# An attention and mixture-of-experts block: the first attention's convolutions, value tile and GpSimd additions in another order

## What was changed

- PE projects tile 3 before the convolution of tile 0. The key convolution (tile 2) is split in three taps and six, with the relative products of heads 0 to 7 between them. The centring and variance of the other tiles, and the relative products of heads 8 to 11, come later.
- The second key step in the lists of ScalarE and VectorE is tile 2 instead of tile 1; VectorE alternates taps of tiles 3 and 1, and then 3 and 4. The affine step of tile 1 goes from VectorE to ScalarE. Tiles 1 and 3 exchange positions in the PSUM banks (tile 1 in bank 4, tile 2 in 3, tile 3 in 2).
- The value tile is normalised, transposed and split after the first scores; tile 4's variance too.
- GpSimd and VectorE wait for each half of the tokens' bias by itself. GpSimd's addition for `xb` waits until VectorE has spread the reciprocal sums of heads 4 to 7 (`rrep_done` 4).

```diff
@@ -192,7 +192,7 @@
         def halves(b, n):
             return bank[b][:, 0:2 * n].rearrange("p (a n) -> p a n", a=2)
 
-        TILE_BANK = [1, 2, 3, 4, 5]
+        TILE_BANK = [1, 4, 3, 2, 5]
         SCORE_BANK, PT_BANK, O0_BANK = [3, 4, 5], [6, 7], [1, 2, 1]
         ROW_PLACE = [bank[b][:, TOK:2 * TOK] for b in (1, 2, 2)]
         PROJ_BANK = [0, 5]
@@ -225,7 +225,7 @@
             "eps_set vpad_zeroed v1p_zeroed pads_zeroed wlow_zeroed taps_built kscale_done parity_done rcbm_done wpos8_done wpos_built xb_done x1b_done "
             "gn_stats gn_aggr gn_steps gn_grp gn_log gn_rstd gn_xn "
             "qkv_done padded conv_acc1 conv_acc3 conv_acc4 centred squared var_done log_done rstd_done nrm_done q_done k_done qsel_ps ksel_ps qhi_done qparts_done khi_done klo_done v_done "
-            "vT_done vhi_done vlo_done u_ps u_act u_dve rel_out0 rel_out1 rel_out2 rel_out3 rel_in0 rel_in1 bias_done score_done nscore_done p_done pT_ps pThi_done pT_done o_done "
+            "vT_done vhi_done vlo_done u_ps u_act u_dve rel_out0 rel_out1 rel_out2 rel_out3 rel_in0 rel_in1 rel_in2 rel_in3 bias_done score_done nscore_done p_done pT_ps pThi_done pT_done o_done "
             "rrec_done rrep_done rrow_ps rrow_done oT_done proj_done x1_done "
             "ln_stats ln_aggr ln_log ln_rstd ln_xn rest_twice lxT_ps lxT_done lxTA_done "
             "q1_ps k1_ps v1_ps qtile_done qblk_done qpos_done k1_done v1hi_done v1lo_done rf_ps rfeat_done rfhi_done rflo_done rfloD_done band_done rcor_ps rcor_done score1_done nmax1_done p1_done "
@@ -262,7 +262,7 @@
                     by_col = bass.AP(rel_d[g].tensor, at + (NREL + IMG - 1) * n,
                                      [[IMG * RELTOK[g], rows_per_tile], [RELTOK[g] - n, IMG], [1, IMG * n]])
                     for a, src in enumerate((by_row, by_col)):
-                        sp.dma_start(relt[g][:, it, a, :, :].rearrange("p k h -> p (k h)"), src).then_inc(S[f"rel_in{g}"], 16)
+                        sp.dma_start(relt[g][:, it, a, :, :].rearrange("p k h -> p (k h)"), src).then_inc(S[f"rel_in{2 * g + it}"], 16)
                 if g == 0:
                     sp.wait_ge(S["qkv_done"], len(QKV_ORDER))
                     for quad, at in enumerate((0, 64 * 2 * CH, CH)):
@@ -332,11 +332,11 @@
 
             for h in range(HEADS0):
                 g, hh = divmod(h, G0)
-                if hh == 0:
-                    pool.wait_ge(S[f"rel_in{g}"], 16 * 2 * TT)
                 if h >= 2:
                     pool.wait_ge(S["nscore_done"], TT * (h - 1))
                 for it in range(TT):
+                    if hh == 0:
+                        pool.wait_ge(S[f"rel_in{2 * g + it}"], 32)
                     rh = relt[g][:, it, 0, :, hh].unsqueeze(2).broadcast_to([128, IMG, IMG])
                     rw = relt[g][:, it, 1, :, hh].unsqueeze(1).broadcast_to([128, IMG, IMG])
                     pool.tensor_tensor(bias0[:, h % 2, it, :].rearrange("p (a b) -> p a b", a=IMG), rh, rw,
@@ -344,6 +344,7 @@
 
             pool.wait_ge(ld["xtok"], 16)
             pool.wait_ge(ld["rows"], 16)
+            pool.wait_ge(S["rrep_done"], 4)
             bproj = rows[:, R_BPROJ:R_BPROJ + CH].unsqueeze(1).broadcast_to([128, TT, CH])
             pool.tensor_tensor(xb[:, :, :], xtok[:, :, :], bproj, ALU.add).then_inc(S["xb_done"], 1)
 
@@ -440,21 +441,6 @@
 
             act.wait_ge(S["pads_zeroed"], 5)
             act.wait_ge(ld["cols"], 16)
-            to_image(0, 0)
-            to_image(1, 1)
-            square(0, 0)
-            to_image(2, 3)
-            deviation(0, 0)
-            square(1, 1)
-            to_image(3, 2)
-            deviation(1, 1)
-            rel_products(0)
-            to_image(4, 4)
-            square(2, 2)
-            square(3, 3)
-            deviation(2, 2)
-            deviation(3, 3)
-
             def high_queries(t):
                 act.wait_ge(S["qsel_ps"], t + 1)
                 act.activation(qparts[t], QSEL[t], ACT.Copy).then_inc(S["qhi_done"], 1)
@@ -463,13 +449,24 @@
                 act.wait_ge(S["ksel_ps"], t + 1)
                 act.activation(khigh[t], KSEL[t], ACT.Copy).then_inc(S["khi_done"], 1)
 
+            to_image(0, 0)
+            to_image(1, 1)
+            to_image(2, 3)
+            square(0, 0)
+            to_image(3, 2)
+            deviation(0, 0)
+            to_image(4, 4)
+            rel_products(0)
+            square(1, 2)
+            square(2, 1)
+            deviation(1, 2)
             high_queries(0)
-            rel_products(1)
+            deviation(2, 1)
+            square(3, 3)
             high_keys(0)
-            act.wait_ge(S["ksel_ps"], 2)
-            high_queries(1)
-            high_keys(1)
-            square(4, 4)
+            act.wait_ge(S["nrm_done"], 3)
+            act.activation(q1v1[:, :], nrm[1][:, :], ACT.Identity, scale=conv_col(1, 10), bias=conv_col(1, 11)).then_inc(S["q_done"], 1)
+            deviation(3, 3)
             def high_values():
                 act.wait_ge(S["vT_done"], 1)
                 act.wait_ge(S["vpad_zeroed"], 1)
@@ -507,7 +504,12 @@
                 if h >= 1:
                     high_transposed0(h - 1)
                 if h == 0:
+                    rel_products(1)
+                    high_keys(1)
+                    high_queries(1)
+                if h == 1:
                     high_values()
+                    square(4, 4)
                 if h in (6, 10):
                     sum_rows(h // 4 - 1)
             high_transposed0(HEADS0 - 1)
@@ -694,30 +696,24 @@
                 src = bank[U_BANK[1]][:, 0:n] if g == 0 else bank[U_BANK[2]][:, TOK:TOK + n]
                 dve.tensor_copy(urel[g][:, 1, :], src).then_inc(S["u_dve"], 1)
 
-            for tap in range(9):
+            for tap in range(3):
                 convolve(1, tap)
-            for tap in range(2):
+            for tap in range(6):
                 convolve(3, tap)
+                convolve(1, tap + 3)
             normalise(0, 0, 0)
             affine(q0, 0, "q_done")
-            for tap in range(2, 5):
-                convolve(3, tap)
+            for tap in range(3):
+                convolve(3, tap + 6)
+                convolve(4, tap)
             rel_products(0)
-            for tap in range(5, 9):
-                convolve(3, tap)
-                convolve(4, tap - 5)
-            normalise(1, 1, 1)
-            affine(q1v1, 1, "q_done")
-            for tap in range(4, 7):
+            for tap in range(3, 9):
                 convolve(4, tap)
-            normalise(2, 2, 2)
+            normalise(1, 1, 2)
             keys(0, 2)
-            convolve(4, 7)
             low_queries(0)
-            convolve(4, 8)
+            normalise(2, 2, 1)
             low_keys(0)
-            normalise(3, 3, 3)
-            affine(v0, 3, "v_done")
 
 
             def low_transposed0(h):
@@ -744,10 +740,10 @@
 
             def negated_scores(h):
                 dve.wait_ge(S["score_done"], h + 1)
-                dve.wait_ge(S["bias_done"], TT * (h + 1))
                 if h >= 2:
                     dve.wait_ge(S["p_done"], TT * (h - 1))
                 for it in range(TT):
+                    dve.wait_ge(S["bias_done"], TT * h + it + 1)
                     dve.tensor_tensor_reduce(out=nscore[:, h % 2, it, :], in0=halves(SCORE_BANK[h % 2], TOK)[:, it, :],
                                              in1=bias0[:, h % 2, it, :], scale=-1.0, scalar=3.0e38, op0=ALU.add, op1=ALU.min,
                                              accum_out=nmax0[:, h, it:it + 1]).then_inc(S["nscore_done"], 1)
@@ -773,7 +769,10 @@
                 if h >= 1:
                     low_transposed0(h - 1)
                 if h == 0:
+                    normalise(3, 3, 3)
+                    affine(v0, 3, "v_done")
                     rel_products(1)
+                if h == 2:
                     low_values()
 
                 if h == 1:
@@ -1060,28 +1059,28 @@
 
             project(0)
             project(1)
+            project(3)
             convolve(0, range(9)).then_inc(S["centred"], 1)
-            project(3)
+            project(2)
             variance(0, 0)
+            project(4)
+            convolve(1, range(3))
+            rel_products(0)
+            convolve(1, range(3, 9)).then_inc(S["centred"], 1)
             centred(1)
-            project(2)
-            variance(1, 1)
-            project(4)
-            rel_products(0)
-            convolve(1, range(9)).then_inc(S["centred"], 1)
-            centred(3)
-            variance(2, 2)
-            variance(3, 3)
-            rel_products(1)
+            variance(1, 2)
             pe.wait_ge(S["u_dve"], 1)
             for t in range(2):
                 select(t, q0, QSEL[t], "qsel_ps")
-
-            pe.wait_ge(S["u_act"], 1)
-            keep_warm(1, ident, cst0[:, 0:TOK], 6)
+            variance(2, 1)
+            centred(3)
+            centred(4)
             pe.wait_ge(S["k_done"], 1)
             for t in range(2):
```

(27 more changed lines are left out.)

## What the kernel has to compute

```
x = x + conv_attention(group_norm(x))      # x: 16 x 16 tokens, 192 channels; the part that the change touches
t = x as 256 tokens; t = t + attention1(ln(t)); t = t + moe(ln(t))     # 8 experts, top 2

qkv = x @ w_qkv.T + b_qkv                  # 12 heads of 16 channels
q, k, v = layer_norm(dwconv3x3(q|k|v)) * g + b     # each channel 3x3 over the image, norm within a head
attn  = (q * 16**-0.5) @ k.T
attn += (q * 16**-0.5) . Rh  (per key row)  +  (q * 16**-0.5) . Rw  (per key column)
o = softmax(attn) @ v + q
return o @ w_proj.T + b_proj
```

## Baseline

| | |
|---|---|
| median of 3 runs | 162.66 us (162.6 to 163.75) |
| profiled execution: its time, its span | 162.1 us, 160.3 us |
| busy, share of the span: PE, DVE, ACT, POOL | 94%, 69%, 56%, 56% |
| chain that ended last: PE, POOL, ACT, DVE | 79%, 6%, 5%, 4% |
| the GpSimd bias additions (L342), 24 | 18.6 us busy, 802 ns each |

### One profiled run, no edit

How to read it: one execution, slowest core, us unless ns; L and a number is a source line. 1 busy time by engine, 2 the same in 40 slices (tenths; PEclk the granted TensorE clock), 3 DMA queues, 4 the chain that set the end, 5 groups by cost and what they waited for, 6 DMA issues and landing times.

```text
span 160.3 us, 2907 instructions
## 1 busy us (share of the span) xinstructions
PE 151.3 (94%) x1005; PEld 129.1 (81%) x1005; DVE 109.9 (69%) x286; ACT 90.1 (56%) x219; POOL 89.1 (56%) x113
## 2 busy tenths in 40 slices
PE   7699999999998689899999999999999999999993
PEld 5378485577687478549997987999999999999993
DVE  0637798689989765493788255484299897687852
ACT  3122527399687567496899614475067757572400
POOL 8599911698579500819977790009708787750000
PEclk9999999999999999999999999999999999999999
DMA  5970032214910000360000350054518878500001
GB/s 165 291 220 0 2 127 73 94 66 105 307 43 4 0 0 0 101 250 0 0 2 4 109 236 0 4 150 196 196 25 286 225 233 271 152 0 2 4 0 49
DMA packets 6548, 16.01 MB, mean 100 GB/s; under 512 B 1374, under 2 KB 3846, under 8 KB 6534
## 3 DMA queue, kind: packets, MB, share of 16 engines
q1 hardware_dynamic: 6246, 15.37, 30.1%
q10 hardware_dynamic: 288, 0.45, 0.8%
HBM read 14.81 MB, written 0.96 MB: 98 GB/s over the span
## 4 chain that ended last, share of the span: by engine, by line
PE 79%; POOL 6%; ACT 5%; DVE 4%; DMA 3%; issue 1%; ACTq 0%; POOLq 0%
PE bank L1380 18%; PE bank L1405 11%; PE bank L990 5%; PE bank L1026 5%; PE bank L1406 5%; POOL attn L342 4%; DMA cols<-in_cols 3%; PE bank L1235 3%; PE bank L1301 2%; POOL tapw L311 2%; PE bank L1016 2%; PE bank L1132 2%; PE bank L1308 2%; PE bank L1099 2%; PE bank L1011 2%; ACT parts L568 2%
## 5 line engine op out<-in xcount | busy, mean ns | idle before, releaser
L360 POOL TENSOR_TENSOR wsplit<-wraw,wsplit 128x768 fp32r<-128x768 f32 (+3 forms) x20 | 38.0, 1921 | 32.2 <-DVE tokw L953 12.0
L1380 PE MATMUL bank<-xparts,wsplit 128*128 128x256 f32 x240 | 30.6, 285 | 0.1
L1380 PEld LDWEIGHTS bank<-xparts,wsplit 128*128 128x128 f32 x240 | 29.3, 191 | 0.7 <-issue 0.4
L434 ACT ACTIVATE wsplit<-wraw 128x1536 fp32r<-128x1536 f32 (+1 forms) x16 | 20.8, 1327 | 9.5 <-DMA wraw<-in_wexp 5.1
L1405 PE MATMUL bank<-wsplit,parts 128*128 128x384 f32 x90 | 26.1, 359 | 0.0
L342 POOL TENSOR_TENSOR attn<-relt 128x256 f32<-128x256 f32 x24 | 18.6, 802 | 12.3 <-DMA relt<-rel_products 7.0
L1406 PE MATMUL bank<-wsplit,parts 128*128 128x192 f32 x90 | 22.5, 250 | 0.0
L614 ACT ACTIVATE parts<-bank 128x512 fp32r<-128x512 f32 x24 | 14.0, 597 | 13.8 <-PE bank L1380 13.6
L915 DVE SCALAR_TENSOR_TENSOR parts<-bank,parts 128x512 fp32r<-128x512 f32 x24 | 15.4, 680 | 3.5 <-ACT parts L614 3.5
L1406 PEld LDWEIGHTS bank<-wsplit,parts 128*128 128x128 f32 x90 | 17.2, 191 | 0.0
L964 DVE SCALAR_TENSOR_TENSOR x<-bank,tokw,x 128x192 f32<-128x192 f32 x31 | 12.6, 415 | 6.5 <-PE bank L1406 4.6
(11 more groups left out here) (207 smaller groups left out, 294.2 us busy)
## 6 DMA issues: line engine op xcount, KB each, us to landing
wraw<-in_wexp SPq DMA_DIRECT2D x8, 768.0 KB, 4.7
wraw<-in_wexp SPq DMA_DIRECT2D x8, 576.0 KB, 4.5
cst<-in_cst SPq DMA_DIRECT2D x1, 544.0 KB, 7.2
rel_products<-ubuf SPq DMA_DIRECT2D x2, 248.0 KB, 2.2
wqkv<-in_wqkv SPq DMA_DIRECT2D x1, 432.0 KB, 5.4
wqkv<-in_wp SPq DMA_DIRECT2D x4, 96.0 KB
cst<-in_cst ACTq DMA_DIRECT2D x1, 376.5 KB, 4.1
w1cat<-in_w1cat SPq DMA_DIRECT2D x1, 336.0 KB, 6.4
```

Of the source, the lines that this page charges most:

```text
L360: pool.tensor_tensor(w[:, 1, a:b], wraw[0:p, e % 2, a:b], w[:, 0, a:b].bitcast(fp32), ALU.subtract).then_inc(S[done], 1)
L434: act.activation(wsplit[:, e % 2, 0, a:b], wraw[:, e % 2, a:b], ACT.Copy).then_inc(S[done], 1)
L1380: last = mm(halves(UP_BANK[u % 4], TOK)[:, i, :], wt, x[:, :], start=(n == 0), stop=(n == len(terms) - 1))
```

## A guess before measuring

The first attention was taken as bound by the chain up to the first scores with bias and by the last heads, paced by GpSimd: 1.4 + 1.9 = 3.3 us, less 0.3 for collisions, gave 159.7 us, range 158.2 to 161.6.

## On the chip

The edit cost 2.2% of the run time.

The changed kernel takes more time, not less: 1.0216 times that of the kernel before (95% interval 1.0154 to 1.0278), 165.7 us in the execution that was profiled against 162.63 us. The median of all its executions is 168.55 us, because in some the TensorE clock stays low for longer, and the ratio leaves those out.

The account below looks back on a forecast made before the run.

Parts of the forecast that it names:

- The late low values end near 34.9 us, and their wait is no longer than before: First attention: low part of the values, behind head 3's negated scores, ends near 34.9 us; head 0's values began at 35.4 before.
- heads 2 and 3 be paced by GpSimd's bias alone: First attention: after GpSimd's first addition, heads 2 and 3 follow without a pause, 1.5 us each, to 33.1 us.
- The first scores at 27.2 us, 3.4 us earlier: Chain up to the first attention's first scores with bias: they start near 27.2 us instead of 30.57, 3.4 us earlier.
- GpSimd's first addition, put at about 26: First bias addition of the first attention: waiting by halves brings it from 27.43 to about 26 us.
- 22.8 forecast: End of the key convolution, ahead of the first scores: estimated at 22.8 us instead of 24.2.
- 1.4 us carried to GpSimd's last run: First stretch of the first attention: gain reaching GpSimd's last run of bias additions, at 45.17 us before: 1.4 us.
- 0.6 us less had been forecast: PE's chain from the values of head 0 up to 44 us: about 0.6 us less, some work now lying before.
- 1.9 us from holding back `xb`: Last heads of the first attention: two VectorE copies end about 0.5 us after GpSimd's last bias, not 2.4: 1.9 us gained.
- The fear that the collision would only move: End of the first attention: `xb` only moves its collision to the next copies; part of the 163.2 us case.
- the 0.3 us set aside for it: Last heads of the first attention: 0.3 us taken off the gain for collisions with the later `xb` and memset.
- The strongest way to be not faster: Heads 0 to 3: late values and relative products delay PE and ScalarE over 2 us, `xb` collision moves; 163.2 us.
- The chance of 0.07 for slower: Whole kernel: slower 0.07, within 1% 0.17, faster by over 1% 0.76.

## Afterwards

### Why the prediction was wrong

The main cause of the measured loss is the place of one VectorE block. The change makes the low part of the values (four operations, 0.74 us) in VectorE's step of head 2, behind the negated scores of head 3 and the low parts of head 1. They ended at 39.94 us, and TensorE stood still for 3.46 us before the product with the values of head 0; then its clock was at the lower level for some 3.3 us. With that block one head earlier and all else of the change kept, the standstill was 0.58 us, the clock stayed full behind it, and the kernel took 159.81 us, 0.9817 times the kernel before (0.9722 to 0.9911), where the whole change took 1.0216 times.

The block's place costs 4.4 us. At a full clock the rest of the change gains 2.5 us (159.7 us against 162.2). A second stretch at the low clock, in the first 13 us, was in the quick execution of the changed kernel that was traced and costs 1.6 us: it isn't the block's, and whether the change makes it more frequent isn't shown. Together that is 3.5 us more than before, and 3.1 to 3.5 were measured (165.7 against 162.2 to 162.6).

- *The late low values end near 34.9 us, and their wait is no longer than before.* This is the step that failed, by 5 us: they ended at 39.94, and TensorE waited for them for 3.46 us. I had let heads 2 and 3 be paced by GpSimd's bias alone. It was done in time, at 34.65; what came last were the scores of head 2, at 35.03, since TensorE's list puts the transpositions of the values ahead of them, and these wait for VectorE. All the rest of two heads on VectorE and ScalarE, between 35 and 38.6 us, then stands ahead of the low values by order alone. About 2 us of the 5 are the low clock in the first 13 us; with a full clock there they ended at 38.0, still 3.1 us late.
- *The clock.* I had no term for it. With the standstill filled by matmuls that do no work, and the wait kept, the clock stayed at 1.00 and the kernel took 162.58 us. The time from the values of head 0 to GpSimd's last run fell by 1.4 us (9.00 against 10.42). In sum, with the low clock at the start in both: 2.9 us later for the standstill and 1.4 us for the clock behind it are 4.3, and 4.4 us lie between the spans of the kernel with the block at head 1 and the changed kernel. The Trainium skill, TensorE: Matmul & The Clock Gate, section "HAM oscillation — how this bites in real kernels", tells of the same pattern, a wait among matmuls behind which the next ones start at the low clock; the traces here agree, with 0.50 behind the standstill in both traces of the changed kernel and 1.00 where the wait was filled.
- *The first scores at 27.2 us, 3.4 us earlier.* With a full clock at the start they came at 28.10, 2.5 us earlier; with the low clock from 9 to 13 us at 30.01. GpSimd's first addition, put at about 26, came at 26.43 with the full clock. The direction held, the size was over a third too large (3.4 for 2.5). With that clock the key convolution ended at 22.99 us for 22.8 forecast; most of the miss lies between it and the scores, 5.1 us for 4.4.
- *1.4 us carried to GpSimd's last run.* At a full clock the kernel with the block at head 1 took 159.5 to 159.9 us, and the kernel before with nothing but the wait of `xb` 160.4 to 160.5. So the front and the new order are worth some 0.8 us beside that wait, and the term was nearly twice too large even without the failed step. One part of it held: from the values of head 0 to GpSimd's last run 9.0 us passed at a full clock, for 9.8 before, where 0.6 us less had been forecast. That the kernel with the block at head 1 comes out at the 159.7 us forecast is luck: the gain is 2.5 us and not 3.0, from a start of 162.2 and not 162.7.
- *1.9 us from holding back `xb`.* Right: with that wait alone the kernel before took 160.4 us at a full clock for 162.2, 1.8 us less. The two copies were done at 51.6 us, not 53.7. The fear that the collision would only move didn't come true, nor did the 0.3 us set aside for it: VectorE worked beside `xb` and the memset at its usual 0.41 us. The Trainium skill, SBUF — State Buffer, section "Terms", has GpSimd and VectorE take a shared pair of ports for a whole instruction, the other blocking fully. The traces agree for the copies, from one place in SBUF to another: in the kernel before the first ended at 51.39 us and the second at 53.67, each 0.08 us behind the end of a GpSimd operation (a bias addition and the memset). VectorE's negated scores weren't held up by GpSimd once the copies were out of the way.
- *The strongest way to be not faster.* It was that the late values and the relative products of heads 8 to 11 hold up TensorE and ScalarE by over 2 us, and that `xb` only moves its collision: 163.2 us. The late values were the right mechanism, at 4.4 us; the collision didn't move, and no run here tells what the relative products cost. The time was 2.5 us short. The chance of 0.07 for slower was far too small for a new order on four engines at once, where any one late block can hold up the rest.

What stays open: why the clock is low from 9 to 13 us in some executions and not in others. A kernel with the code of before in those microseconds showed it as well, from 8.7 to 15.5 us (the kernel before with only the low values moved), and the kernel with the block at head 1 in one of four. A stretch of 3.4 us of it costs 1.6 to 2 us. Open too is why the clock stayed low for 3 us behind one standstill and for 20 behind the same in another execution.

### What to carry to other kernels

When a block of small operations is moved later in one engine's list, look at what stands ahead of it there by order alone, and who waits for it: four operations of 0.74 us in the wrong place cost 4.4 us and hid a gain of 2.5 us. Price a new wait of TensorE with the clock behind it, and check a proposed order by following the producer of each wait back across all engines, not only the one that paced it before. A large change is best timed piece by piece: some seven tenths of what this one could bring (1.8 of 2.5 us) was one line on GpSimd.

### What the runs showed of the hardware

- Behind a TensorE standstill of 3.4 us the granted clock was 0.50 in each of the three traces that had one unfilled, for some 3.3, 6.8 and 20 us, and did not fall where the gap was filled but for 0.57 us. In the longest case it stayed low though PE was busy throughout behind the standstill (18.50 of 18.50 us). In one trace it fell behind a wait of only 1.25 us too, near 63 us.
- Two VectorE copies of 128x128 f32 from SBUF to SBUF took 3.12 us beside a bias addition, GpSimd's addition for `xb` and its memset, and 0.97 us together when only a bias addition ran beside the first. VectorE's fused score operation kept its 0.41 us beside the addition for `xb` and beside the memset, when no copy was held up ahead of it.
